# Scatters of an expert layer: two outstanding at most in the last sixteen

## The chip, the cores and the metric

The kernel runs on one core of a Trainium2 chip. The metric is device microseconds of one launch, lower is better. The core has five instruction streams that meet only at semaphores: PE (TensorE: matmuls and transposes), DVE (VectorE), ACT (ScalarE), POOL (GpSimd) and SP, which here only issues DMAs. ACT and POOL issue DMAs as well. A DMA raises its semaphore by 16 when it has landed.

## The reference, cut to what matters

Two transformer layers on 1024 tokens of 256 features, each an attention-like mixer and a mixture of experts, every one followed by a residual sum and a layer norm. The change lies in the first mixture of experts, 16 experts of which each token takes four:

```python
logits = jnp.einsum('bsh,eh->bse', x, router_w) + expert_bias
scores = jax.nn.softmax(logits, axis=-1)
top_w, top_idx = jax.lax.top_k(scores, TOP_K)          # TOP_K = 4
top_w = top_w / jnp.sum(top_w, axis=-1, keepdims=True)
g = jnp.einsum('bsh,khe->bske', x, gate_proj)
u = jnp.einsum('bsh,khe->bske', x, up_proj)
act = jax.nn.silu(g) * u
out = jnp.einsum('bske,keh->bskh', act, down_proj)
sel = jnp.take_along_axis(out, top_idx[..., None], axis=2)
return jnp.sum(sel * top_w[..., None], axis=2)
```

The kernel computes only the chosen experts of each token.

## The kernel before

The 1024 tokens stand in eight tiles of 128 (`NT = 8`, `HALF = 4`), in SBUF as `XB`. After the router each token's four experts are sorted by number, so pick 0 is its lowest expert. VectorE works out, for each token and pick, a row of the DRAM table `xg`, where every expert has 1024 rows, and puts the row numbers into `slots` (a part of the tile `tix`), first for tiles 0 to 3 and then for 4 to 7 (`slots_ready`). POOL then writes the tokens to their rows with 32 indirect DMAs, one for each token tile `t` and pick `k`, each 128 rows of 1 KB (`scatter`, line 696). I call them scatters. The first twelve take tiles 0 to 3 with picks 0 to 2; the next four tiles 4 to 7 with pick 0. The last sixteen, the "late" scatters, are tiles 4 to 7 with picks 1 and 2 and all eight tiles with pick 3.

Four **marks** (line 706, a tiny POOL instruction behind a wait) raise the semaphore `level` when all scatters of pick 0, 1, 2 and 3 have landed. An expert's tokens are packed into tiles of 128. Expert 0 can only be a pick 0, expert 1 only a pick 0 or 1, and so on, so tiles of expert 0 need mark one, of expert 1 mark two, of expert 2 mark three, all others mark four. With the given inputs, experts 0, 1 and 2 hold 446, 300 and 456 tokens: tiles 0 to 3, 4 to 6 and 7 to 10; expert 3 begins with tile 11.

The expert layer is a pipeline over 47 tiles. ACT waits for the tile's mark and loads it from `xg` into `XG` (line 1065). PE transposes it (line 2221); ACT and VectorE split it into a high and a low part (lines 1080 and 1699); PE multiplies it with the expert's gate and up weights (the helper at line 1870, six matmuls), ACT does the SiLU (line 1099) and VectorE the product, PE transposes that (line 2245), ACT copies it (line 1105), PE multiplies with the down weights (1870 again), and ACT copies the result out (line 1120) and stores it to `yg` (line 1072). ACT's stream is written in a fixed order: in its round i it copies tile i+1's tokens, loads tile i+3, does tile i's SiLU and tile i-1's copy, so a late step holds up what stands behind it.

The weights of four experts fit in SBUF. Experts 0 to 2 are split into high and low parts by POOL before this layer begins. After the last mark POOL splits expert 3 and then each further expert (lines 737 to 746); for these it first waits until PE has used up the expert whose place it takes (lines 737 and 743). SP loads the next expert's weights as POOL gets on. After the splits POOL fetches each token's four results from `yg` with 32 indirect DMAs, the **gathers** (line 772), of which at most two are outstanding: before a gather POOL waits for the one before the last. Then PE sums them and the next layer begins.

Of the kernel before, what the change touches and what calls it, by code (L numbers as in the profile page):

```python
# [28 lines left out]
def build_kernel(nc, a, out):  # L29
# [3 lines left out]
    NT = T // P  # L33
    KD = D // P
    TB = S // P
    HALF = NT // 2
# [26 lines left out]
    with ExitStack() as ctx:  # L63
        def sb(name, shape, dt=F32):
            return ctx.enter_context(nc.sbuf_tensor(name, shape, dt))

        def sem(name):
            return ctx.enter_context(nc.semaphore(name))
# [9 lines left out]
        TOP0 = 4  # L78
# [39 lines left out]
        XB = sb("XB", [P, NT, D])  # L118
# [276 lines left out]
        scattered = [sem(f"scattered{k}") for k in range(TOP0)]  # L395
# [141 lines left out]
        def _(sp):  # L537
# [15 lines left out]
            def load_expert(e, par):  # L553

                land_g, _, _, land_d, _, _ = MOE.slot(par)
                sp.dma_start(land_g.rearrange("p (k c) -> p k c", k=KD),
                             a["gateup0"][bass.ds(e, 1)].rearrange("o (k p) i -> p (o k) i", p=P)
                             ).then_inc(ld_exp[par], 16)
                sp.dma_start(land_d.rearrange("p (c d) -> p c d", d=D),
                             a["down0"][bass.ds(e, 1)].rearrange("o (c p) d -> p (o c) d", p=MOE.IP)  # L560
                             ).then_inc(ld_exp[par], 16)
# [67 lines left out]
        def _(pool):  # L629
# [59 lines left out]

            pool.wait_ge(xg_zero, 16)  # L690

            def scatter(t, k):


                n = t * TOP0 + k
                pool.indirect_dma_start(  # L696
                    out=xg, out_offset=bass.IndirectOffsetOnAxis(ap=slots[:, n:n + 1], axis=0),
                    in_=XB[:, t, :], in_offset=None).then_inc(scattered[k], 16)

            def landed(k):  # L700


                pool.wait_ge(scattered[k], 16 * NT)
                if k > 0:
                    pool.wait_ge(level, k)
                pool.tensor_tensor(round_mark[:, 0:1], round_mark[:, 1:2], round_mark[:, 2:3], ALU.add).then_inc(level, 1)
# [2 lines left out]
            pool.wait_ge(x_act, HALF)  # L709
            for k in range(TOP0 - 1):  # L710
                for t in range(HALF):
                    scatter(t, k)
            pool.wait_ge(slots_ready, 2)
            pool.wait_ge(x_act, NT)
            for k in range(TOP0 - 1):
                for t in range(HALF, NT):
                    scatter(t, k)
                    if k > 0 and t == HALF + 1:
                        landed(k - 1)
            for t in range(NT):  # L720
                scatter(t, TOP0 - 1)
                if t == 1:
                    landed(TOP0 - 2)
            landed(TOP0 - 1)
            pool.wait_ge(level, TOP0)

            pool.wait_ge(tables_ready, 1)
# [1135 lines left out]
        def _(pe):  # L1863
# [283 lines left out]
            def moe_pe():  # L2147

                def gate_up(i):

                    q, hf, c = step_of(i)
                    b = step_bank(i)
                    if i % (2 * CHUNKS) == 0:
                        pe.wait_ge(gate_split, q + 1)
                    before = bank_before(i)
                    if i == 0:
                        pe.wait_ge(lo_done, 4 * (NT // 2))
                    elif i == 1:
                        pe.wait_ge(rt_read, 1)
                    elif i == AHEAD + 1:  # L2160
                        pe.wait_ge(cw_step, CW_COPIED)
                    else:
                        pe.wait_ge(sil_done, before + 1)
                    _, gh, gl, _, _, _ = quad_slot(q)
                    for up in range(2):
                        if up and i >= 2 and i != AHEAD + 1:
                            if before < AHEAD:
                                pe.wait_ge(up_copied, before + 1)
                            else:
                                pe.wait_ge(mixed_dve, before - AHEAD + 1)  # L2170
                        lhs = [(chunk_of(gh, k, up, c), chunk_of(gl, k, up, c)) for k in range(KD)]
                        mm3(bank(b + up), lhs, xm(hf), True, True).then_inc(gate_up_mm, 1)
# [10 lines left out]
                def down(i, tiles=range(HALF)):  # L2183

                    q, hf, c = step_of(i)
                    if i % (2 * CHUNKS) == 0:
                        pe.wait_ge(down_split, q + 1)
                    if 0 in tiles:
                        pe.wait_ge(h_lo_done, i + 1)
                    if i < 2 * CHUNKS and c == 0:  # L2190
                        pe.wait_ge(y_seeded, 2 + (hf + 1) * NT // 4)
                    _, _, _, _, dh, dl = quad_slot(q)
                    cols = slice(c * D, (c + 1) * D)
                    for t in tiles:
                        p = slice(t * P, (t + 1) * P)
                        ins = mm3(pair_bank(hf * HALF + t), [(h_hi[:, i % TURNED, p], h_lo[:, i % TURNED, p])],
                                  [(dh[:, cols], dl[:, cols])], False, True)
                    return ins
# [318 lines left out]
```

## Time and profile before

| | us |
|---|---|
| median of 3 runs | 627.04 |
| lowest and highest run | 624.78, 630.12 |
| the profiled execution, its own time | 624.54 |
| the span that its profile shows | 622.7 |
| POOL's scatters, first and last start | 101.7, 145.1 |
| POOL's gathers, first and last start | 236.2, 290.8 |

A profile shows one execution. Times in rows count from the span's start. A row in order of time tells when an instruction began, how long it took, and in brackets how long its engine sat idle ahead of it and what ended that. "issue" there is a wait that the profile can put down to nothing, "remote" one whose releaser is not known. Ends of matmuls are modelled, and records of some instructions and semaphores are missing. For a DMA that POOL issues, the row shows how long POOL was at it, not when the data landed.

### The profile page before, as it was taken

What the parts mean: (1) busy time and instruction counts of PE and PEld (TensorE: products, weight loads), DVE (VectorE), ACT (ScalarE), POOL (GpSimd) and SP (SyncE); (2) the same over time, 40 slices, a digit from 0 to 9 for tenths busy, and PEclk for the clock granted to TensorE, in tenths of its full rate; (3) what the DMA queues carried; (4) which work ended last, traced back from release to release, by engine and by line L of the source; (5) the groups of instructions that cost most, each with busy time, mean ns of one, the idle gap of its engine ahead of it and who ended that gap; (6) DMA issues with size and microseconds to landing.
All of it is one profiled execution on the core that took longest, in us unless ns stands there. A gap on an engine that the chain in (4) does not pass through costs nothing.

```text
span 622.7 us, 9605 instructions
## 1 busy us (share of the span) xinstructions
PE 538.9 (87%) x3073; PEld 438.2 (70%) x3073; DVE 325.2 (52%) x721; ACT 226.8 (36%) x533; POOL 349.4 (56%) x316
## 2 busy tenths in 40 slices
PE   8998986045899998969888777899999999999995
PEld 4665675035798987947555336788888888888884
DVE  4646686612466443404299996761533433334375
ACT  3655442302455665511441103444222222222233
POOL 3484023678578885564047865025665685579080
PEclk9989987666999998979899996979999999999998
DMA  8999891243567766532000007001432333333121
GB/s 255 370 387 383 310 331 43 76 144 97 171 201 217 215 192 203 164 110 74 1 0 2 0 0 228 2 1 57 146 111 76 102 95 107 104 104 123 38 67 68
DMA packets 72865, 83.71 MB, mean 134 GB/s; under 512 B 7617, under 2 KB 63698, under 8 KB 72818
## 3 DMA queue, kind: packets, MB, share of 16 engines
q1 hardware_dynamic: 33490, 38.90, 20.3%
q10 hardware_dynamic: 35968, 35.26, 16.9%
q0 software_dynamic: 3360, 8.93, 4.5%
q8 instruction: 27, 0.44, 0.3%
q14 instruction: 20, 0.16, 0.1%
HBM read 48.61 MB, written 34.47 MB: 133 GB/s over the span
## 4 chain that ended last, share of the span: by engine, by line
PE 56%; DVE 12%; DMA 9%; issue 7%; POOL 5%; ACT 2%; POOLq 1%; another core or an unknown queue 0%; ACTq 0%; DVEq 0%; SPq 0%
PE PS L1870 44%; DMA FA<-yg,tix 6%; DVE FA L1822 2%; DMA FA<-xg 2%; DVE PS L1804 2%; PE PS L2332 1%; PE PS L1967 1%; PE PS L1945 1%; PE PS L2221 1%; POOL EW L740 1%; POOL xg L696 1%; PE PS L2344 1%; DVE HC L1325 1%; POOL FA L772 1%; DMA ED<-in_down 1%
## 5 line engine op out<-in xcount | busy, mean ns | idle before, releaser
L1870 PE MATMUL PS<-XH,EW 128*128 128x512 f32 x400 | 134.4, 401 | 0.2 <-DVE EW L1225 0.2
L1870 PEld LDWEIGHTS PS<-XH,EW 128*128 128x128 f32 x400 | 76.8, 192 | 16.8 <-DVE EW L1225 0.7
L1594 DVE TENSOR_TENSOR FA<-OGATE,PS 128x512 f32<-128x512 f32 x42 | 28.9, 687 | 106.7 <-ACT OGATE L1020 89.4
L1870 PE MATMUL PS<-EW,XH 128*128 (+2 forms) x252 | 78.2, 393 | 3.5 <-issue 2.2
L1870 PE MATMUL PS<-XL,EW 128*128 128x512 f32 x200 | 79.7, 399 | 0.0
L1020 ACT ACTIVATE OGATE<-PS 128x512 f32<-128x512 f32 x48 | 28.7, 598 | 126.0 <-PE PS L1870 126.0
L1870 PE MATMUL PS<-EW 128*128 128x256 f32 x288 | 62.9, 284 | 0.6 <-DVE W1L L1599 0.4
L813 POOL TENSOR_TENSOR FA<-FA,QT 128x1024 f32<-128x1024 f32 (+1 forms) x16 | 37.4, 2340 | 37.5 <-DVE FA L1822 37.5
L1870 PE MATMUL PS<-EW,W1L 128*128 128x256 f32 x192 | 54.3, 283 | 0.0
L1870 PEld LDWEIGHTS PS<-EW 128*128 128x128 f32 x288 | 49.3, 190 | 4.3 <-DVE W1L L1599 1.5
L1870 PEld LDWEIGHTS PS<-EW,XH 128*128 128x128 f32 x252 | 45.3, 200 | 8.7 <-issue 3.2
L1599 DVE TENSOR_TENSOR W1L<-FA,EW 128x512 fp32r<-128x512 f32 x48 | 48.9, 1027 | 2.8 <-ACT EW L1036 2.8
L1870 PE MATMUL PS<-EW,XL 128*128 (+2 forms) x126 | 47.0, 373 | 0.0
L696 POOL DMA_INDIRECT xg<-XB,tix x32 | 31.7, 992 | 22.5 <-DVE tix L1410 13.8
L877 POOL TENSOR_TENSOR FA<-FA,HC 128x512 f32<-128x512 f32 x24 | 34.1, 1429 | 18.0 <-DMA HC<-cw_room 18.0
L1870 PEld LDWEIGHTS PS<-XL,EW 128*128 128x128 f32 x200 | 38.6, 193 | 7.5
L1870 PE MATMUL PS<-EW,EHH 112*128 x188 | 41.3, 312 | 2.7 <-issue 2.6
L877 POOL TENSOR_TENSOR FA<-FA,QT 128x512 f32<-128x512 f32 x24 | 34.1, 1428 | 13.6 <-DMA QT<-cw_room 13.6
L1699 DVE TENSOR_TENSOR XL<-PS,XH 128x256 fp32r<-128x256 f32 x47 | 19.9, 423 | 36.2 <-ACT XH L1080 27.6
L1710 DVE TENSOR_TENSOR SQ<-SIL,PS 128x224 f32<-128x224 f32 x47 | 18.2, 387 | 39.4 <-ACT SIL L1099 36.5
L772 POOL DMA_INDIRECT FA<-yg,tix x28 | 26.8, 956 | 20.6 <-DMA FA<-yg,tix 16.8
L1822 DVE TENSOR_TENSOR_SCAN FA<-FA,PS 128x1024 f32<-128x1024 f32 x16 | 36.6, 2286 | 0.5
(385 smaller groups left out, 1233.9 us busy)
## 6 DMA issues: line engine op xcount, KB each, us to landing
xg<-EQ ACTq DMA_DIRECT2D x1, 16384.0 KB, 61.3
EG<-in_gateup SPq DMA_DIRECT2D x16, 448.0 KB, 4.1
yg<-EQ ACTq DMA_DIRECT2D x1, 6016.0 KB, 19.9
FA<-xg ACTq DMA_DIRECT2D x47, 128.0 KB
yg<-FA ACTq DMA_DIRECT2D x47, 128.0 KB
ED<-in_down SPq DMA_DIRECT2D x16, 224.0 KB, 5.4
EG<-in_gateup SPq DMA_DIRECT2D x16, 192.0 KB
FA<-in_gateup SPq DMA_DIRECT2D x16, 192.0 KB, 3.2
```

Of the source, the lines that this page charges most:

```text
L696: pool.indirect_dma_start(out=xg, out_offset=bass.IndirectOffsetOnAxis(ap=slots[:, n:n + 1], axis=0), in_=XB[:, t, :], in_offset=None).the ...
L772: pool.indirect_dma_start(out=BACK[t][:, k, :], out_offset=None, in_=yg, in_offset=bass.IndirectOffsetOnAxis(ap=packed[:, n:n + 1], axis=0 ...
L813: pool.tensor_tensor(QS[:, v % 2, c], STATE[:, v % 2, c], QT[:, c], ALU.mult).then_inc(qs_done, 1)
L877: pool.tensor_tensor(mixed[:, v % MIXED, :], mixed[:, v % MIXED, :], spread_w[v % SPREADS], ALU.mult).then_inc(weighted, 1)
L1020: act.activation(sil_t[:, i % 2, :], bank(b), ACT.Silu).then_inc(sil_done, 1)
L1594: dve.tensor_tensor(mixed[:, i % MIXED, :], sil_t[:, i % 2, :], bank(step_bank(i) + 1), ALU.mult).then_inc(mixed_dve, 1)
L1599: dve.tensor_tensor(h_lo[:, v % TURNED, :], mixed[:, v % MIXED, :], h_hi[:, v % TURNED, :].bitcast(F32), ALU.subtract).then_inc(h_lo_done, 1)
L1699: dve.tensor_tensor(XL[:, :, c], bank(2 + i % 2)[:, 0:D].rearrange("p (k c) -> p k c", k=KD), XH[:, :, c].bitcast(F32), ALU.subtract).then ...
L1710: dve.tensor_tensor(HH[:, i % 2, 0:I], SIL[:, i % 2, 0:I], bank(i % 2)[:, I:2 * I], ALU.mult).then_inc(sh_ready, 1)
L1804: dve.tensor_tensor(spread_v(v), KT, spread_v(v), ALU.mult).then_inc(d1_done, 1)
L1822: dve.tensor_tensor_scan(STATE[:, v % 2, :], DEC, spread_v(v), 0.0, ALU.mult, ALU.add).then_inc(s_done, 1)
L1870: ins = pe.matmul(o, l, r, start=start and i == 0, stop=stop and i == n - 1, skip_group_check=True)
```

## The change

The scatters keep their order. The first sixteen, and late scatters 0 and 1, are issued as before. Each later one first waits until the late scatter two places ahead has landed: the late scatters raise `scattered[2]` and `scattered[3]` by turns, 16 for each. Since these two semaphores are taken, the first twelve scatters raise `scattered[0]` for pick 0 and `scattered[1]` for picks 1 and 2, and the four of tiles 4 to 7 with pick 0 raise `scattered[0]`. The marks stay, with waits that cover the same scatters by the new counts, and stand at other places: before late scatters 2, 5 and 9, and behind the last.

```diff
--- before.py
+++ after.py
@@ -689,18 +689,17 @@
 
             pool.wait_ge(xg_zero, 16)
 
-            def scatter(t, k):
+            def scatter(t, k, signal):
 
 
                 n = t * TOP0 + k
                 pool.indirect_dma_start(
                     out=xg, out_offset=bass.IndirectOffsetOnAxis(ap=slots[:, n:n + 1], axis=0),
-                    in_=XB[:, t, :], in_offset=None).then_inc(scattered[k], 16)
-
-            def landed(k):
-
-
-                pool.wait_ge(scattered[k], 16 * NT)
+                    in_=XB[:, t, :], in_offset=None).then_inc(scattered[signal], 16)
+
+            def reached_level(k):
+
+
                 if k > 0:
                     pool.wait_ge(level, k)
                 pool.tensor_tensor(round_mark[:, 0:1], round_mark[:, 1:2], round_mark[:, 2:3], ALU.add).then_inc(level, 1)
@@ -709,19 +708,27 @@
             pool.wait_ge(x_act, HALF)
             for k in range(TOP0 - 1):
                 for t in range(HALF):
-                    scatter(t, k)
+                    scatter(t, k, min(k, 1))
             pool.wait_ge(slots_ready, 2)
             pool.wait_ge(x_act, NT)
-            for k in range(TOP0 - 1):
-                for t in range(HALF, NT):
-                    scatter(t, k)
-                    if k > 0 and t == HALF + 1:
-                        landed(k - 1)
-            for t in range(NT):
-                scatter(t, TOP0 - 1)
-                if t == 1:
-                    landed(TOP0 - 2)
-            landed(TOP0 - 1)
+            for t in range(HALF, NT):
+                scatter(t, 0, 0)
+            late = [(t, k) for k in range(1, TOP0 - 1) for t in range(HALF, NT)] + [(t, TOP0 - 1) for t in range(NT)]
+            for j, (t, k) in enumerate(late):
+                if j >= 2:
+                    pool.wait_ge(scattered[2 + j % 2], 16 * (j // 2))
+                if j == 2:
+                    pool.wait_ge(scattered[0], 16 * NT)
+                    reached_level(0)
+                if j == HALF + 1:
+                    pool.wait_ge(scattered[1], 16 * NT)
+                    reached_level(1)
+                if j == 2 * HALF + 1:
+                    reached_level(2)
+                scatter(t, k, 2 + j % 2)
+            for j in range(2):
+                pool.wait_ge(scattered[2 + j], 16 * NT)
+            reached_level(TOP0 - 1)
             pool.wait_ge(level, TOP0)
 
             pool.wait_ge(tables_ready, 1)
```

POOL's stream around the late scatters, before. `xg<-XB,tix` is a scatter, `round_mark` a mark; the first row's five are the rest of the first sixteen, with late scatters 0 and 1.

```order
L696 DMA xg<-XB,tix 16384x256 x5
L706 TENSOR_TENSOR round_mark<-round_mark 128x1 [waits scattered0]
L696 DMA xg<-XB,tix 16384x256 x4
L706 TENSOR_TENSOR round_mark<-round_mark 128x1 [waits level,scattered1]
L696 DMA xg<-XB,tix 16384x256 x4
L706 TENSOR_TENSOR round_mark<-round_mark 128x1 [waits level,scattered2]
L696 DMA xg<-XB,tix 16384x256 x6
L706 TENSOR_TENSOR round_mark<-round_mark 128x1 [waits level,scattered3]
```

Only the marks wait here; four, four and six scatters stand in a row between them. The same place with the change, down to late scatter 10:

```order
L696 DMA xg<-XB,tix 16384x256 x5
L705 TENSOR_TENSOR round_mark<-round_mark 128x1 [waits scattered0,scattered2]
L696 DMA xg<-XB,tix 16384x256
L696 DMA xg<-XB,tix 16384x256 [waits scattered3]
L696 DMA xg<-XB,tix 16384x256 [waits scattered2]
L705 TENSOR_TENSOR round_mark<-round_mark 128x1 [waits level,scattered1,scattered3]
L696 DMA xg<-XB,tix 16384x256
L696 DMA xg<-XB,tix 16384x256 [waits scattered2]
L696 DMA xg<-XB,tix 16384x256 [waits scattered3]
L696 DMA xg<-XB,tix 16384x256 [waits scattered2]
L705 TENSOR_TENSOR round_mark<-round_mark 128x1 [waits level,scattered3]
L696 DMA xg<-XB,tix 16384x256
```

Every late scatter from the third on now stands behind a wait on `scattered2` or `scattered3`, its own or the mark's ahead of it (late scatters 2, 5 and 9 have theirs there), and the second and the third mark have moved up by one scatter. The number of instructions on POOL's stream is the same, and no other engine's stream differs but in line numbers.

## Rows read from the trace of the kernel before

**Rows 1.** The page's first line.

```profile
span 622.7 us, 9605 instructions
```

**Rows 2.** The chain of waits, in order of time: start, length, what.

```profile
138.69 3.64 issue
...
142.76 2.62 issue
...
147.46 1.46 issue
...
154.22 5.13 DMA FA<-xg
...
289.49 2.70 DMA FA<-yg,tix
```

**Rows 3.** POOL in time: start, length, line, operation, tiles, [idle before <- releaser].

```profile
125.72 0.97 POOL L696 DMA_INDIRECT xg<-XB,tix  x1 [0.30 <-issue]
127.00 0.97 POOL L696 DMA_INDIRECT xg<-XB,tix  x1 [0.30 <-issue]
127.99 0.20 POOL L706 TENSOR_TENSOR round_mark<-round_mark 128x1 f32<-128x1 f32 x1
...
129.64 0.97 POOL L696 DMA_INDIRECT xg<-XB,tix  x1 [0.30 <-issue]
...
133.19 0.20 POOL L706 TENSOR_TENSOR round_mark<-round_mark 128x1 f32<-128x1 f32 x1
...
145.12 0.96 POOL L696 DMA_INDIRECT xg<-XB,tix  x1 [0.30 <-issue]
147.59 0.19 POOL L706 TENSOR_TENSOR round_mark<-round_mark 128x1 f32<-128x1 f32 x1 [1.50 <-DMA xg<-XB,tix]
```

**Rows 4.** ACT in order of time, columns as in rows 3; ACTq: DMA issues.

```profile
128.36 2.81 ACTq L1065 DMA_DIRECT2D FA<-xg  x3
...
136.64 0.34 ACTq L1065 DMA_DIRECT2D FA<-xg  x1
141.50 0.36 ACT L1099 ACTIVATE SIL<-PS 128x224 f32<-128x224 f32 x1 [5.66 <-remote]
144.30 0.38 ACT L1105 ACTIVATE EHH<-PS 112x256 fp32r<-112x256 f32 x1 [2.44 <-remote]
147.78 0.38 ACT L1080 ACTIVATE XH<-PS 128x256 fp32r<-128x256 f32 x1 [3.10 <-PE PS L2221]
```

**Rows 5.** PE in order of time, columns as in rows 3.

```profile
136.66 0.36 PE L1870 MATMUL PS<-EW,XL 128*128 x1
...
137.22 0.66 PE L1870 MATMUL PS<-EW,XH 128*128 x2
...
138.32 0.37 PE L1870 MATMUL PS<-EW,XL 128*128 x1
...
148.91 1.11 PE L1870 MATMUL PS<-EW,XH 128*128 x2 [1.46 <-issue]
...
165.04 0.67 PE L1870 MATMUL PS<-EW,XH 128*128 x2
...
167.42 0.66 PE L1870 MATMUL PS<-EW,XH 128*128 x2
```

**Rows 6.** VectorE in time, beside the first twelve scatters, columns as in rows 3.

```profile
116.45 0.42 DVE L1396 TENSOR_TENSOR PR<-CW,tif 128x256 bf16<-128x256 f32 x1 [1.71 <-remote]
```

**Rows 7.** POOL's gathers in order of time, columns as in rows 3.

```profile
270.65 0.95 POOL L772 DMA_INDIRECT FA<-yg,tix  x1 [1.03 <-DMA FA<-yg,tix]
...
273.65 0.95 POOL L772 DMA_INDIRECT FA<-yg,tix  x1 [0.78 <-DMA FA<-yg,tix]
```

**Rows 8.** Waits of POOL, 150 to 236 us: total us, times, longest.

```profile
POOL round_mark L743 <- PE PS L1870: 11.3, 6, 3.0
...
POOL round_mark L737 <- PE PS L1870: 2.1, 2, 1.1
```

**Rows 9.** Windows: stretch, busy us (instructions) per engine, granted clock, DMA share, GB/s.

```profile
148.00:154.00 6.00, 5.09 (x20) 4.67 (x21) 2.43 (x7) 2.74 (x9) 5.83 (x6) 0.57 0.20 66
```

## The prediction

> **What bounds the kernel now.** I read the page first, then the chain of waits around the change, then POOL, ACT and PE in order of time there.
>
> Tiles are counted from 0, and so are the late scatters, the last 16. The whole span is 622.7 us [rows 1]. Around the change the chain [rows 2] passes through POOL's scatters, their first mark, ACT's tile load and PE. The reader should see what comes next: three pieces called "issue" (3.64, 2.62 and 1.46 us), 7.72 us in which the chain waits for nothing that the profile shows. The same stretch seen from ACT [rows 4] and PE [rows 5]: PE has ended tile 1's gate-up by 137.02, and ACT, free since 136.98, starts the SiLU that needs nothing else at 141.50, after 5.66 us of a wait marked "remote". Its next two copies of PE's results start at 144.30 and 147.78, and PE's next gate-up, which needs the last of them, begins at 148.91, 10.2 us after the one before it ended at 138.69. So ACT learns of finished PE work several us late. I call this **the gap**. It ends when the scatters do: POOL's last mark stands at 147.59 [rows 3]. In the earlier run of twelve scatters VectorE, waiting for its own last instruction, starts 1.71 us late [rows 6]. In the gathers' stretch, which already keeps two outstanding [rows 7], no wait stands as "remote". That is all the trace says on the gap's cause: it goes together with back-to-back scatters.
>
> Behind the gap, PE makes a tile every 2.38 us (165.04 to 167.42) [rows 5], while POOL waits 11.3 + 2.1 = 13.4 us for PE's tiles to free weight slots [rows 8]. The chain's last stretch before the next layer is POOL's gathers, to 292 us [rows 2].
>
> **The change, part by part.** *Added*: 14 waits in front of the last 14 scatters, in seven pairs on two semaphores. *Moved*: the first mark behind the landing of late scatter 0; the second and the third mark to before, not after, a scatter that they don't cover. Nothing is removed; 32 scatters and four marks stay, and no other engine's stream changes. Behind each wait on POOL stand the later scatters, then the marks, then the split of expert 3; ACT waits for the marks and PE for the split.
>
> *Pace.* Back to back, a scatter starts 1.28 us after the one before (125.72 to 127.00), a pair every 2.56 us [rows 3]. With the wait a pair takes as long as one scatter from its start to the release of who waits for it, if that is more. No row shows a scatter behind such a wait, so bounds: below, the last scatter, started at 145.12, released the mark at 147.59, 2.47 us [rows 3], under 2.56, so the waits cost nothing (a gain has no source here, the issue itself is the floor); above, the gathers, which have the same rule of two, start 3.00 us apart per pair (270.65 to 273.65) [rows 7], 0.44 us more, seven times 3.1 us. I take the lower, 0: same operation, same tensors, same engines.
>
> The Trainium skill's "DMA: Bandwidth & Descriptors" (Anatomy of one DMA) puts a GpSimd DMA at about 2.0 us plus its bytes over 436 GB/s, and says most of the 2 us is the target's write receipt, heaviest in HBM. For 128 KB that would be an estimate of 2.3 us, and the pace's term again 0; if its remark on HBM made these writes slower than the gathers' reads, the term would exceed 3.1 us. The rows say the opposite here: 2.47 us to HBM, within 0.2 of that estimate, and 3.00 from it.
>
> *Crossing loads.* ACT issues three tile loads of 128 KB from 128.36 on [rows 4], beside late scatters 2 and 3. The second mark, at 133.19, found its semaphore full without idling, so the scatter of 129.64 had landed within 3.55 us [rows 3]. One pair at 3.55 for 2.56 is +1.0 us; bounds 0 (they land as elsewhere) and 2.0 (two pairs). I take 1.0, the middle.
>
> *First mark.* It now waits for late scatter 0: 125.72 + 2.47 = 128.19 against 127.99, +0.2 us; with the gathers' 3.00, 128.72, +0.7. This one lies on the chain. The second and third marks are one scatter nearer to what they cover; tile 4, the first that needs mark two, is asked for at 136.64, 3.3 us after it [rows 4], so 0.
>
> *The train's end* is thus 0.2 + 1.0 = 1.2 us later, between 0.2 and 0.7 + 3.1 + 2.0 = 5.8.
>
> *What waits for it.* The split of expert 3 starts after the last mark, now 147.8, so at 149.0. It is covered: PE needs it at tile 11, some 3 × 2.38 us after 165.04 (tile 8, the fifth after 148.91's tile 3), at 172 [rows 5], and POOL idles for PE 13.4 us in the splits that follow [rows 8]. So 0, and if PE were earlier, the whole 1.2. The gap: if it lasts as long as the scatters, PE's restart moves from 148.91 by the same 1.2. The first mark's 0.2 lies ahead of the gap and inside the 1.2.
>
> **Sum**: +1.2 us. The profiled execution took 624.54 (622.7 span + 1.84 around it), so 625.7 in its terms; the median of the runs, 627.04, is 2.5 above it, so I forecast **628.2 us** (627.2 to 632.8 by the bounds). What can be told from no change is about 1%, 6.3 us, so this counts as the same.
>
> Why the gap stays in my forecast: the cap hardly changes what is in flight. At 2.47 us of life and 1.28 us of spacing, two scatters are outstanding already, so POOL would issue the same transfers at nearly the same rate; and the first run of scatters shows late starts with no loads crossing at all [rows 6].
>
> **Rivals.**
>
> *The gap goes* (chance 0.33). For it: no "remote" wait stands in the gathers' stretch, which differs by the cap of two, the direction and the slower pace [rows 7]; a small pause may let the signals through. Against: the pace barely changes. Price: tile 3's gate-up would start a tile after tile 2's 137.22, at 139.6 and not 148.91, 9.3 us. PE would also not restart at 0.57 of its clock in 148 to 154 us, where it was busy 5.09 us [rows 9]: at full clock 5.09 × 0.57 = 2.9, some 2.2 us less. Together 11.5. POOL can follow by at most 13.4 - 1.2 = 12.2 [rows 8], and the chain's end is POOL's. The tiles are there: the first eleven need only experts 0 to 2, split before the phase, and marks one to three. Tile loads that meet weights, as the one of 5.13 us at 154.22 [rows 2], take some back. I say -9, between -6.5 and -12: 618 us, 615 to 620.5. In a half form (chance 0.07) one of the three late signals remains, about -4.5: 622.5.
>
> The page "Perfetto Trace Analysis" of the Trainium skill (Summary: the profiler window per engine type) has TensorE's reported end as an estimate. By it PE itself might be late and not its signal; the starts on ACT above would be the same, and then a cap on scatters has less to act on. No row here tells the two apart.
>
> *The change doesn't do what it says* (0.14): each wait is met when it is reached (2.47 under 2.56, and the loads land as elsewhere), nothing moves but the mark, +0.2: 627.2 us.
>
> *Slower* (0.12): POOL's wait for a landing replaces nothing and becomes the train's pace. It decides at a pair's 2.56 us: at the gathers' 3.00 and with two crossing pairs the train is 5.8 us longer. The gap, ending with it, holds back one more PE signal, and those came 2.80 and 3.48 us apart (141.50, 144.30, 147.78) [rows 4]: 3 more. 627.04 + 8.8 = 636 us, 633.5 to 638. For it: the only capped DMAs in the trace do run at 3.00. Against: 2.47.
>
> **How the numbers follow.** Forecast 0.34, no effect 0.14, gap halved 0.07, gap gone 0.33, slower 0.12. Faster by over 1%: 0.33. Within 1%: 0.34 + 0.14 + 0.07 = 0.55. Slower: 0.12. The range 615 to 632 leaves out nearly all of the slower case and a little of the others' ends; cases of two sizes hold most of the chance, so the likeliest one's own range, 627.2 to 632.8, stands beside it.
>
> **What the profile after would show.** Pace: starts of the late scatters, still 1.28 us apart, with idle time put down to a DMA only around 130 to 134 us. Mark one at 128.2, the last at 148.8. The gap: ACT's second SiLU, 141.50 now; near 137.1 if the gap goes, near 142 or later if it stays; PE's fourth gate-up near 150, or 140. POOL's waits for PE on L743 and L737 (their numbers shift) stay near 13 us, or fall to a few. The forecast is wrong if ACT's first copies follow PE's ends within some tenths of a us, or if a pair of scatters needs 3 us.

## The result and the profile after

The change took **623.79 us** (median of 31 runs, 617.72 to 631.29), the kernel before 626.95 us beside it (31 runs); their ratio is **0.9948 [0.9923, 0.9973]**. So it is faster by half a per cent, about 3.2 us, where 1.2 us more were forecast. (Ratios here leave disturbed runs out, among them two of 1753 us of the kernel before, and medians don't, so the two can differ a little.)

The profiled execution of the change took 623.69 us. Its page begins:

```profile
span 621.9 us, 9606 instructions
```

That is 0.8 us less than [rows 1], and the stretch around the change shows no gain. POOL in order of time (start, length, line, operation, tiles, idle time ahead and what ended it), seven rows from late 0 to the last mark:

```profile
122.44 0.97 POOL L696 DMA_INDIRECT xg<-XB,tix  x1 [0.30 <-issue]
...
124.91 0.19 POOL L705 TENSOR_TENSOR round_mark<-round_mark 128x1 f32<-128x1 f32 x1 [0.23 <-DMA xg<-XB,tix]
...
131.24 0.97 POOL L696 DMA_INDIRECT xg<-XB,tix  x1 [0.70 <-DMA xg<-XB,tix]
...
139.51 0.97 POOL L696 DMA_INDIRECT xg<-XB,tix  x1 [0.43 <-DMA xg<-XB,tix]
...
142.19 0.97 POOL L696 DMA_INDIRECT xg<-XB,tix  x1 [0.42 <-DMA xg<-XB,tix]
143.47 0.97 POOL L696 DMA_INDIRECT xg<-XB,tix  x1 [0.31 <-issue]
146.00 0.19 POOL L705 TENSOR_TENSOR round_mark<-round_mark 128x1 f32<-128x1 f32 x1 [1.57 <-issue]
```

The first scatter of a pair idles 0.42 or 0.43 us for a landing (late 6, at 131.24, 0.70), the second 0.31 as at 143.47: a pair takes 2.68 us (139.51 to 142.19) against 2.56 in [rows 3]. From late 0 to the last mark it is 23.56 us (122.44 to 146.00), in [rows 3] 21.87.

ACT in the same stretch, two rows (ACTq: a DMA that ACT issues), and the starts of tile 2's and tile 3's gate-up on PE:

```profile
135.62 0.70 ACTq L1072 DMA_DIRECT2D FA<-xg  x1
...
143.49 0.36 ACT L1106 ACTIVATE SIL<-PS 128x224 f32<-128x224 f32 x1 [6.71 <-remote]
```

```profile
138.00 0.65 PE L1877 MATMUL PS<-EW,XH 128*128 x2
...
149.15 1.09 PE L1877 MATMUL PS<-EW,XH 128*128 x2
```

The gap stands as in [rows 4] and [rows 5]: tile 1's SiLU comes after a "remote" wait of 6.71 us, and PE's gate-ups start 11.15 us apart. By this trace alone the forecast would look right in its mechanism. It is one execution of a kernel whose runs spread over 13.6 us; four more traces, below, show what it hides.

POOL's waits for PE in the splits that follow (146 to 236 us: total, times, longest) and the window behind the gap (busy us per engine, then granted clock, DMA share, GB/s), for [rows 8] and [rows 9]:

```profile
POOL round_mark L750 <- PE PS L1877: 13.8, 7, 2.6
POOL round_mark L744 <- PE PS L1877: 1.7, 3, 1.1
```

```profile
148.00:154.00 6.00, 6.00 (x30) 5.47 (x30) 2.21 (x6) 2.21 (x7) 5.39 (x6) 0.70 0.32 74
```

POOL still waits 15.5 us for PE there, so the train's later end was covered. The granted clock is 0.70 of full speed, between its two levels of 1.2 and 2.4 GHz (0.57 in [rows 9]).

### The profile page after: what moved, and what is told of

It is laid out like the page before. It is cut to its first block, busy times and chain, and to the rows that moved or that the text cites. A ratio compares the mean times of both kernels' runs of the same rounds, so it can differ in the third digit from the quotient of the medians.

```text
span 621.9 us, 9606 instructions
## 1 busy us (share of the span) xinstructions
PE 536.3 (86%) x3073; PEld 436.2 (70%) x3073; DVE 325.7 (52%) x721; ACT 226.5 (36%) x533; POOL 348.9 (56%) x316
## 4 chain that ended last, share of the span: by engine, by line
PE 56%; DVE 12%; issue 8%; DMA 7%; POOL 5%; ACT 2%; ACTq 1%; POOLq 1%; DVEq 0%
PE PS L1877 43%; DMA FA<-yg,tix 7%; DVE FA L1829 2%; DVE PS L1811 2%; PE PS L2339 1%; POOL EW L747 1%; PE PS L1952 1%; PE PS L1974 1%; DVE HC L1332 1%; PE PS L2252 1%; PE PS L2228 1%; DMA FA<-xg 1%; PE PS L2138 1%; PE PS L2351 1%; POOL FA L779 1%
## 5 line engine op out<-in xcount | busy, mean ns | idle before, releaser
L1877 PE MATMUL PS<-EW,XL 128*128 (+2 forms) x126 | 47.1, 374 | 0.0
L884 POOL TENSOR_TENSOR FA<-FA,HC 128x512 f32<-128x512 f32 x24 | 34.8, 1457 | 17.0 <-DMA HC<-cw_room 11.4
L1877 PEld LDWEIGHTS PS<-EW,W1L 128*128 128x128 f32 x192 | 36.7, 191 | 0.0
## 6 DMA issues: line engine op xcount, KB each, us to landing
yg<-EQ ACTq DMA_DIRECT2D x1, 6016.0 KB, 20.3
```

Source lines behind the costliest of these rows:

```text
L884: pool.tensor_tensor(mixed[:, v % MIXED, :], mixed[:, v % MIXED, :], spread_w[v % SPREADS], ALU.mult).then_inc(weighted, 1)
L1877: ins = pe.matmul(o, l, r, start=start and i == 0, stop=stop and i == n - 1, skip_group_check=True)
```

## Experiments

Two theories were set against each other. **Pauses**: scatters that go out back to back hold up signals between PE and ACT; whatever makes POOL pause lets them through. **Train's end**: the tiles wait until the last scatter, however the train is paced, and the gain lies elsewhere (in the semaphores, the earlier marks, or chance).

### What belongs to the gap

**e1_sems**: the kernel before with the change's semaphores, no limit.

```diff
-                    in_=XB[:, t, :], in_offset=None).then_inc(scattered[k], 16)
+                    in_=XB[:, t, :], in_offset=None).then_inc(scattered[signal], 16)
```

> The kernel before with the change's semaphores for the first sixteen scatters and its marks' sums, but no wait between scatters. If the waits between the late scatters make the gain (pace theory), this runs like before: within 0.3%. If the gain lies ahead of the late scatters, in fewer semaphores for the first twelve (semaphore theory), it gains as the change did, about 0.5%, and VectorE's late starts beside the first twelve (0.87, 0.53 and 1.71 us before) shrink.

628.81 us, ratio 1.0022 [0.9978, 1.0067]. The semaphores alone gain nothing.

**f1_marks**: e1_sems with marks two and three one scatter earlier, as the change has them.

```diff
+                    if k == 2 and t == HALF + 1:
+                        landed(1)
                     scatter(t, k, k)
-                    if k > 0 and t == HALF + 1:
-                        landed(k - 1)
+                    if k == 1 and t == HALF + 1:
+                        landed(0)
...
+                if t == 1:
+                    landed(TOP0 - 2)
                 scatter(t, TOP0 - 1, TOP0 - 1)
-                if t == 1:
-                    landed(TOP0 - 2)
```

> Kernel before with the change's semaphores for the first sixteen and with marks 2 and 3 one scatter earlier, as the change has them; no limit on outstanding scatters. If the earlier marks give the change's gain (theory 'marks'), the ratio is that of the change, 0.993 to 0.997. If the gain comes from the pauses alone (theory 'pauses'), the ratio stays at that of the kernel with only the semaphores, 1.000 to 1.005, and tile 3's gate-up still comes 3 to 4 us behind the last scatter.

627.48 us, ratio 1.0002 [0.9953, 1.0051]. By time the earlier marks gain nothing that can be told, but the interval overlaps the change's own, and the trace is not that of the kernel before. Both marks now wait: across mark two a scatter starts 2.08 us behind the one before it, where it is 1.35 us in the kernel before, and the last scatter comes 0.9 us later. One tile more got through before the gap: tile 3's gate-up starts 14.0 us behind late 0, ahead of the last scatter, where 3 to 4 us behind it was expected. So in this trace a pause at a mark does what the limit's pauses do, and what share of the change's gain belongs to its earlier marks is not shown.

**e4_skip**: the kernel before without the last eight scatters, so all fourth picks are missing from the result.

```diff
-            for t in range(NT):
-                scatter(t, TOP0 - 1)
-                if t == 1:
-                    landed(TOP0 - 2)
-            landed(TOP0 - 1)
+            landed(TOP0 - 2)
+            pool.wait_ge(level, TOP0 - 1)
+            pool.tensor_tensor(round_mark[:, 0:1], round_mark[:, 1:2], round_mark[:, 2:3], ALU.add).then_inc(level, 1)
```

> The kernel before without its last eight scatters (pick 3), so those tokens' shares are missing; mark four follows mark three at once, at 138.6 and not 147.6. If the scatters make the gap, it ends with them: PE's tile 3 starts near 140 to 141, 8 us earlier, and 6 to 9 us are gained. If the gap has another cause, it stays to about 148 and at most 2 us are gained.

614.84 us, ratio 0.9828 [0.9761, 0.9894]. Its SiLUs on ACT, tiles 1 to 3:

```profile
138.27 0.36 ACT L1097 ACTIVATE SIL<-PS 128x224 f32<-128x224 f32 x1 [1.69 <-PE PS L1868]
...
139.94 0.36 ACT L1097 ACTIVATE SIL<-PS 128x224 f32<-128x224 f32 x1 [0.76 <-PE PS L1868]
...
142.32 0.36 ACT L1097 ACTIVATE SIL<-PS 128x224 f32<-128x224 f32 x1 [0.79 <-PE PS L1868]
```

A SiLU every 1.7 to 2.4 us, no "remote" wait: with the last eight scatters the gap goes too, and 10 us are gained. That prices the gap from above, for this run also has less traffic, and mark four comes 11.9 us behind late 0 instead of 21.9.

**e3_one**: the late scatters with one outstanding.

```diff
-                if j >= 2:
-                    pool.wait_ge(scattered[2 + j % 2], 16 * (j // 2))
+                if j >= 1:
+                    pool.wait_ge(scattered[2], 16 * j)
```

(Against the change; the marks move along, and `scattered[2]` takes all sixteen.)

> The late scatters with one outstanding at most. A scatter is then 2.5 to 2.6 us after the one before, the sixteen take about 41 us and not 21, so the last mark comes near 168 us. Pace theory: PE's signals get through between the scatters, so the gap is gone or short, PE runs tiles 3 to 10 meanwhile, and the time is that of before or better, 615 to 627. If the gap just lasts as long as the scatters do, it is 20 us longer: 640 to 648.

635.71 us, ratio 1.0163 [1.0078, 1.0248]: slower, and between the two times expected. But its gate-ups on PE, tiles 2, 3 and 5, then 6 and 10:

```profile
142.23 0.66 PE L1876 MATMUL PS<-EW,XH 128*128 x2
...
144.60 0.65 PE L1876 MATMUL PS<-EW,XH 128*128 x2
...
149.33 0.65 PE L1876 MATMUL PS<-EW,XH 128*128 x2
...
156.34 1.09 PE L1876 MATMUL PS<-EW,XH 128*128 x2
...
179.21 1.11 PE L1876 MATMUL PS<-EW,XH 128*128 x2 [0.47 <-issue]
```

A tile every 2.37 us (142.23 to 144.60, and twice that to 149.33) in the middle of the scatters. So the gap doesn't need the train to end: a pause of 1.7 us after each scatter is enough, and "train's end" falls. What makes this kernel slower is the train's length: a scatter every 2.7 us, the last mark at 174.55, and tiles 6 and 10 held back behind marks three and four, which ACT's fixed order waits for.

**e2_all32**: all 32 scatters with two outstanding.

```diff
+            for j, (t, k) in enumerate(order):
...
+                if j >= 2:
+                    pool.wait_ge(scattered[2 + j % 2], 16 * (j // 2))
```

> All 32 scatters with two outstanding at most. Pace theory: more of the same, at least the change's 0.5%, with shorter late starts of VectorE beside the first twelve too. If a scatter's pace has nothing to do with it: the first run is a little longer (the waits bind by 0.1 us per pair, 0.6 us for twelve), but it ends ahead of the second half's row numbers, so like the change within 0.2%.

622.15 us against 625.02, ratio 1.0014 [0.9972, 1.0056]: no more than the change, and not told apart from no change, where at least the change's 0.5% was expected. The first twelve scatters run before the tiles begin. In its trace one tile more gets through than in the kernel before, and little is left of that at tile 10 (last row of the table below).

### The change again, and the kernel before again

The first trace of the change and the runs' times disagreed, so both kernels were traced again, unchanged.

> The change once more, for a second trace. Theory 'the gap is as long, the trace before began luckier': from late 0 to tile 3's gate-up 26 to 28 us as in the first trace (26.7), and the gain, if any, lies elsewhere. Theory 'pauses shorten the gap in some executions': under 25 us here or a tile more gets through before it.

> The change, third trace. Theory 'the limit lets a tile or two more through before the gap, in most executions': tile 1's Silu about 12 us behind late 0, as in the second trace (11.8) and in the four other kernels with the limit, and 70 to 73 us from the first scatter to tile 10's output copy. Rival 'no difference, the second trace was chance': Silu of tile 1 at 15 to 21 us, 74 to 76 us.

> The change, fourth trace. Theory 'the limit lets a tile or two more through before the gap': tile 1's Silu about 12 us behind late 0, 70 to 73 us from the first scatter to tile 10's output copy. Rival 'no difference': 15 to 21 us and 74 to 76 us.

> The change once more, with more rounds. If the limit lets one or two tiles more through in most executions: ratio 0.993 to 0.997, and 47 to 48 us from late 0 to tile 10's output copy in the trace (49.5 to 51.2 without the limit). If it does nothing: 0.998 to 1.002.

> The kernel before once more, for a second trace. From late 0 to tile 3's gate-up 23.2 us in the first trace, from the first scatter to late 0 24.0 us (21.5 in the change's). If the 2.5 us between the first scatter and late 0 are chance, this trace may show either; if they belong to the kernel, 24 us again.

> The kernel before, third trace. Both theories: tile 1's Silu 15 to 18 us behind late 0, 74 to 76 us from the first scatter to tile 10's output copy, as in the two before (75.2, 75.4). Under 73 us here would say that the kernel before has short gaps too.

What the traces say, in us from the start of late 0 (SiLUs on ACT, restart: PE's first gate-up behind the gap, tile 10: the copy of its result on ACT):

| trace | last scatter | SiLU 1 | SiLU 2 | tiles before the gap | restart | tile 10 |
|---|---|---|---|---|---|---|
| before, first | 19.4 | 15.8 | 23.2 | 3 | 23.2 | 51.2 |
| b1_before | 19.4 | 17.3 | 24.2 | 3 | 24.1 | 50.5 |
| b2_before | 19.4 | 15.8 | 23.3 | 3 | 23.2 | 50.2 |
| e1_sems | 19.4 | 15.8 | 24.0 | 3 | 24.0 | 50.7 |
| change, first | 21.0 | 21.1 | 25.1 | 3 | 26.7 | 52.8 |
| a1_change | 21.1 | 11.8 | 14.8 | 4 | 23.1 | 47.1 |
| a2_change | 21.3 | 12.0 | 13.7 | 5 | 26.3 | 47.3 |
| a3_change | 21.6 | 11.8 | 13.4 | 5 | 25.1 | 47.5 |
| g2_change_again | 21.6 | 11.9 | 13.5 | 5 | 23.4 | 43.6 |
| f1_marks | 20.3 | 11.4 | 18.3 | 4 | 24.7 | 49.5 |
| e2_all32 | 21.3 | 12.2 | 20.7 | 4 | 25.0 | 50.2 |

The SiLUs of a3_change, tiles 1 to 4, and then those of b2_before, tiles 1 and 2:

```profile
136.80 0.36 ACT L1106 ACTIVATE SIL<-PS 128x224 f32<-128x224 f32 x1 [1.40 <-issue]
...
138.48 0.36 ACT L1106 ACTIVATE SIL<-PS 128x224 f32<-128x224 f32 x1 [0.77 <-POOL round_mark L705]
...
144.41 0.36 ACT L1106 ACTIVATE SIL<-PS 128x224 f32<-128x224 f32 x1 [2.55 <-PE PS L1877]
...
149.89 0.36 ACT L1106 ACTIVATE SIL<-PS 128x224 f32<-128x224 f32 x1 [0.52 <-POOL round_mark L705]
```

```profile
140.77 0.36 ACT L1099 ACTIVATE SIL<-PS 128x224 f32<-128x224 f32 x1 [5.47 <-remote]
...
148.24 0.36 ACT L1099 ACTIVATE SIL<-PS 128x224 f32<-128x224 f32 x1 [0.76 <-PE PS L2221]
```

With the limit the gap *begins* later in four traces of five: SiLUs 1 and 2 come on time or nearly, and the slow stretch starts at tile 3's SiLU instead of tile 1's. The gate-ups of a3_change, tiles 3 to 5, show where it lies now:

```profile
139.33 0.65 PE L1877 MATMUL PS<-EW,XH 128*128 x2
...
142.58 0.67 PE L1877 MATMUL PS<-EW,XH 128*128 x2 [0.64 <-issue]
...
150.09 1.11 PE L1877 MATMUL PS<-EW,XH 128*128 x2 [1.13 <-issue]
```

It still *ends* with the train: PE restarts 23 to 26 us behind late 0, the last scatter starts at 21 to 22. One or two tiles more are done by then, and at tile 10 the mean over five traces is 47.7 us against 50.6 over three of the kernel before: **3.0 us** sooner, the size of the first gain by time. The gain reaches the end of the layer: from the first scatter to the start of the last gather the three traces of the kernel before need 189.1 to 189.4 us (e1_sems 188.4, f1_marks 189.1, e2_all32 188.0), the five of the change 183.0 to 187.3, on average 3.8 less. The first trace of the change is the odd one: its tile 0 was already 3 us later behind late 0 than in the other traces of both kernels (SiLU at 12.5 us against 9.3 to 9.6), and its tile 1 came no sooner. Timed again the change gave 0.9987 [0.9928, 1.0046] and 0.9966 [0.9926, 1.0006], b1_before against its own kind 1.0018 [0.9973, 1.0062]. These hold no gain and the first one alike; only the first comparison, with the most runs, tells the change from none. The expectation that a trace of the kernel before would never show under 74 us from the first scatter to tile 10 missed by 0.3 (73.7 in b2_before), and g2_change_again's tile 10 came before the 47 to 48 us expected; the other traces of the change did what "pauses" says.

### Making more of it

If pauses let the tiles through, useful work should be put into them. The split of expert 3, four POOL operations of 5.0 us together that used to stand behind the last mark, needs nothing from the scatters.

**f4_one8** and **f2_paced**: late 8 to 15 with one outstanding; f2_paced also puts the split's four operations behind late 8 to 11.

```diff
-                if j >= 2:
+                if 2 <= j < 8:
                     pool.wait_ge(scattered[2 + j % 2], 16 * (j // 2))
+                if j >= 8:
+                    for s in range(2):
+                        pool.wait_ge(scattered[2 + s], 16 * ((j + 1 - s) // 2))
...
                 scatter(t, k, 2 + j % 2)
+                if j in (8, 9, 10, 11):
+                    next(work)
```

(`work` yields the operations of the splits in their old order, from expert 3 on; the loop behind the train runs what is left. f4_one8 lacks the last two lines.)

> Late 0 to 7 as in the change; late 8 to 15 one outstanding, expert 3's split behind the train as before. Theory 'pauses': no gap, tiles 0 to 7 flow, then PE waits for expert 3's gate and up weights, split at 158 to 162; tile 8's gate-up at 161 to 163, where the change has it at 162 too: 622 to 627 us. Theory 'train's end': tile 3's gate-up at 158 to 160, 633 to 638 us.

> Late 0 to 7 as in the change; late 8 to 15 one outstanding, and the four operations of expert 3's split put into the pauses behind late 8 to 11. Theory 'pauses' (a scatter that goes out alone lets the signals between PE and ScalarE through): no gap, gate-ups of tiles 0 to 8 every 2.3 to 2.8 us from 132, last scatter at 155 to 157, last mark at 157 to 159, 614 to 619 us, ratio 0.982 to 0.992. Theory 'train's end' (the tiles wait for the last scatter however it is paced): tile 3's gate-up at 158 to 161, 633 to 638 us.

629.63 us, 1.0012 [0.9956, 1.0069], and 629.29 us, 1.0025 [0.9983, 1.0067]: the time was missed. The gap is gone in both, yet ACT stops later. Tile 7's and tile 8's SiLU in f2_paced, and two rows of its POOL:

```profile
151.94 0.36 ACT L1116 ACTIVATE SIL<-PS 128x224 f32<-128x224 f32 x1 [0.78 <-PE PS L1887]
...
166.40 0.36 ACT L1116 ACTIVATE SIL<-PS 128x224 f32<-128x224 f32 x1 [12.87 <-POOL round_mark L705]
```

```profile
157.21 0.97 POOL L696 DMA_INDIRECT xg<-XB,tix  x1 [4.09 <-DMA xg<-XB,tix]
...
165.59 0.19 POOL L705 TENSOR_TENSOR round_mark<-round_mark 128x1 f32<-128x1 f32 x1 [1.56 <-issue]
```

Tile 11's load, ahead of tile 8's SiLU in ACT's order, needs the last mark, and that came at 165.59 and not at the 157 to 159 expected: beside flowing tiles a scatter doesn't land within 2.5 us (POOL waited 4.09 for the one that it had started at 152.15, 5.06 us before). A pause is paid for in the mark behind it.

**f3_two_split**: two outstanding throughout, the four operations behind late 8 to 11.

> The change with the four operations of expert 3's split behind late 8 to 11, two outstanding as in the change. Theory 'pauses': each operation of 0.6 to 2.1 us empties the queue, the gap is half as long or less, and the split is done when the tiles need it: 617 to 622 us. Theory 'train's end': the last scatter goes out 5 us later, so does tile 3's gate-up (154), and PE is the bound behind it: 627 to 630 us.

621.49 us, ratio 0.9927 [0.9877, 0.9976]. POOL's first operation, late 12 and 14, and the last mark; then SiLUs 1 and 2 on ACT, tile 11's load and SiLU 8:

```profile
140.49 0.96 POOL L726 TENSOR_SCALAR EW<-EG 128x896 fp32r<-128x896 f32 x1
...
149.44 0.98 POOL L696 DMA_INDIRECT xg<-XB,tix  x1 [0.16 <-issue]
...
155.33 0.97 POOL L696 DMA_INDIRECT xg<-XB,tix  x1 [3.63 <-DMA xg<-XB,tix]
...
159.13 0.19 POOL L705 TENSOR_TENSOR round_mark<-round_mark 128x1 f32<-128x1 f32 x1 [1.56 <-issue]
```

```profile
139.47 0.36 ACT L1113 ACTIVATE SIL<-PS 128x224 f32<-128x224 f32 x1 [1.20 <-issue]
...
141.35 0.36 ACT L1113 ACTIVATE SIL<-PS 128x224 f32<-128x224 f32 x1 [0.97 <-PE PS L1884]
...
159.48 0.34 ACTq L1079 DMA_DIRECT2D FA<-xg  x1
159.93 0.36 ACT L1113 ACTIVATE SIL<-PS 128x224 f32<-128x224 f32 x1 [3.66 <-PE PS L1884]
```

No gap, not even ahead of the first operation; but ACT idles 3.66 us until the load that needs the last mark is out.

**f5_early_mark**, run again as **g1_split_again**: only three of the operations in the train, and no wait before late 12 to 15, so that the mark comes sooner.

```diff
-                if j >= 2:
+                if 2 <= j < 12:
                     pool.wait_ge(scattered[2 + j % 2], 16 * (j // 2))
...
                 scatter(t, k, 2 + j % 2)
+                if j in (8, 9, 11):
+                    next(work)
```

> The change with three of the four operations of expert 3's split in the train (behind late 8, 9 and 11), the fourth behind the train, and late 12 to 15 without a wait. Theory 'pauses': no gap as in the kernel with all four in the train under two outstanding, and the last mark 3 us earlier there (at about late 0 + 28 instead of + 31), so that ScalarE's wait of 3.7 us for it goes: 616 to 620 us, ratio 0.984 to 0.991. Rival 'any four back to back bring the gap again': late 12 to 15 hold the signals up for 4 to 6 us, no better than the kernel with all four: 621 to 625 us.

> The kernel with three operations of expert 3's split in the train once more, beside the change on the same chip. If its gain over the kernel before is the gap's: ratio 0.980 to 0.990, and 41 to 44 us from late 0 to tile 10's output copy. If the first measurement was luck: 0.990 or above.

619.70 us, **0.9838 [0.9778, 0.9897]**, and again 617.49 us, **0.9830 [0.9776, 0.9883]**: at the median 8.4 and 8.9 us faster than the kernel before, and 5.2 and 8.6 us faster than the change beside it (624.92 and 626.05 us). In g1_split_again POOL's operations, the last scatter and the last mark, the gate-ups of tiles 4, 5, 7 and 8 on PE, and the window of [rows 9]:

```profile
135.59 0.96 POOL L726 TENSOR_SCALAR EW<-EG 128x896 fp32r<-128x896 f32 x1
...
137.91 2.14 POOL L729 TENSOR_TENSOR EW<-EG,EW 128x896 fp32r<-128x896 f32 x1
...
142.50 0.64 POOL L734 TENSOR_SCALAR EW<-ED 112x512 fp32r<-112x512 f32 x1
...
147.18 0.97 POOL L696 DMA_INDIRECT xg<-XB,tix  x1 [0.30 <-issue]
149.72 0.19 POOL L705 TENSOR_TENSOR round_mark<-round_mark 128x1 f32<-128x1 f32 x1 [1.56 <-issue]
```

```profile
140.21 0.65 PE L1884 MATMUL PS<-EW,XH 128*128 x2
...
142.57 0.65 PE L1884 MATMUL PS<-EW,XH 128*128 x2
...
147.40 0.65 PE L1884 MATMUL PS<-EW,XH 128*128 x2
...
151.35 0.66 PE L1884 MATMUL PS<-EW,XH 128*128 x2
```

```profile
148.00:154.00 6.00, 4.90 (x32) 3.93 (x31) 2.88 (x8) 3.19 (x11) 4.28 (x6) 1.00 0.48 141
```

A tile every 2.4 us through the scatters, at full granted clock behind them, and tile 10's copy 41.3 us behind late 0. Only tile 8 comes 3.95 us behind tile 7: the last four scatters, up to 147.18, go out back to back, and 1.5 us are lost where they do.

**f6_split_only** and **f7_nolimit**: the operations behind late 8 to 11, or behind 8, 9 and 11, but no limit on outstanding scatters at all.

```diff
                 scatter(t, TOP0 - 1, TOP0 - 1)
+                if t in (0, 1, 3):
+                    next(work)
```

> The kernel before, with the change's semaphores for the first sixteen and expert 3's split behind late 8 to 11; no limit on outstanding scatters. If the pauses that the four operations make are enough by themselves: no gap, ratio 0.988 to 0.997 as with the limit. If the limit of two is what counts: the gap begins before the first operation as in the kernel before (tile 1's Silu at late 0 + 15.8), 625 to 632 us, ratio 1.000 to 1.010.

> The fastest kernel so far (three operations of expert 3's split in the train) without any limit on outstanding scatters. If the limit has a worth of its own: the gap begins before the first operation (tile 1's Silu 14 to 17 us behind late 0), 2 to 4 us above the fastest: 620 to 624 us, ratio 0.987 to 0.994. If the operations do it all: 616 to 620 us, ratio 0.980 to 0.987.

619.88 us, 0.9855 [0.9700, 1.0009], and 620.52 us, 0.9872 [0.9832, 0.9913]; the first, with few runs, doesn't exclude no change, and neither of its expectations came whole: the gap begins early, and the time is still low. SiLUs 1 and 2 in f6_split_only:

```profile
139.39 0.36 ACT L1105 ACTIVATE SIL<-PS 128x224 f32<-128x224 f32 x1 [4.41 <-remote]
...
140.62 0.36 ACT L1105 ACTIVATE SIL<-PS 128x224 f32<-128x224 f32 x1 [0.33 <-POOL round_mark L705]
```

Without the limit the gap begins at tile 1 as in the kernel before, and ends with the split's operations instead of with the train. So the operations do most of it. What the limit adds on top, 0.983 against 0.987, fits the 2 to 4 us expected of f7_nolimit, but lies within the intervals.

## Why the prediction missed

**What bounds the kernel** held: the gap is the stage's loss, it belongs to back-to-back scatters, and taking it away is worth about the 9 us that the rival "the gap goes" priced (e4_skip 10 us, the best version 8 to 9).

**Pace** was forecast at 0 and came at 0.12 us a pair, 0.8 in all, between its bounds (0 and 3.1). The nearest row, 2.47 us, was the right one to take; a start to release of about 2.6 us is what a pair of 2.68 means. **Crossing loads**: forecast +1.0, found about +0.4 (from late 2 to late 7 the first trace loses 0.78 us, and three pairs' pace is 0.36 of it). **First mark**: 2.47 us behind late 0 and not 2.27, the +0.2 of the forecast. **The train's end**: forecast +1.2, measured 23.56 against 21.87 from late 0 to the last mark, +1.7, of which the three terms make 1.4; the four later traces have +1.7 to +3.7, inside the bounds of 0.2 and 5.8. **The split's cover** held, with 15.5 us of waits for PE behind it.

On a scatter's landing the Trainium skill's "DMA: Bandwidth & Descriptors" (Latency and other measured facts) says that HBM answers far later under high load than on average, and that this makes up most of a DMA's fixed cost. The runs agree in direction: about 2.5 us in a train without tiles beside it, 5.9 us in f3_two_split (149.44 to 155.33) while tiles were loaded and stored; no run singles out HBM's part.

**The failed step** is *the gap ends with the train → +1.2*, together with its reason, "the cap hardly changes what is in flight". The gap's end does go with the train, as forecast. I took its beginning as fixed. In four traces of five the small pauses at the limit and at the moved marks, 0.1 to 0.4 us a pair, moved the beginning by one or two tiles of 2.4 us, while PE restarted 1.0 us later on average (24.5 against 23.5 us behind late 0). These four are 3.1 to 7.0 us ahead at tile 10 and the first trace is 2.2 behind; the mean is the 3.0. In the four, ACT's SiLU 1 follows PE within half a microsecond again, the first of the two signs that the forecast named for being wrong. Forecast and median lie 628.2 - 623.8 = 4.4 us apart: the 3.0 gained and the 1.2 that was forecast as lost make 4.2 of it.

Among the rivals this was "half form", priced at 622.5 us, 1.3 from the median, and given 0.07. The mistake of weighing was to treat the stall as there or not there, 0.34 and 0.33, when three late signals in a row make a stall that can lose one of them. That two scatters are outstanding with and without the limit says nothing on whether POOL pauses.

Open: which part of the chip is held up. Signals to ACT and VectorE's own [rows 6] came late beside the scatters. That PE itself ended late, the rival that goes by its modelled ends, is not excluded by a run; its recorded starts speak against it, as PE began tile 2's gate-up at 137.22, 0.56 us behind the last start in tile 1's [rows 5], while ACT began tile 1's SiLU at 141.50. And no run separates POOL's issuing from the scatters' traffic, since a pause thins out both.

## What to carry to other kernels

A stall that other engines show beside a run of DMAs from POOL, with waits marked "remote" or "issue", can be shortened by letting POOL pause; the best pause is work that has to be done on POOL anyway. Price the pause by what stands behind the last DMA of the run (here a mark that ACT's fixed order waits for): one outstanding took the gap away and gave all of it back. And where runs spread wider than the effect, read several traces: one of five here showed the stall as long as without the change.

## What was not expected of the hardware

- In the first trace of the change a tile load of ACT's took 0.70 us to issue (135.62). That is no rule beside scatters: in [rows 4] the load at 136.64, inside the train as well, took 0.34, and so did every load with a row of its own inside the train in the change's later traces.
- A pause of tenths of a microsecond per pair moved the start of a 10 us stall by one or two tiles, while beside four scatters in a row without a pause, at the end of g1_split_again's train, a tile took 3.95 us instead of 2.4.
